# Mixing attention heads in two halves of the array's rows, and local attention on 8 x 16 query tiles

**Profiler page.** One profiled execution on the slowest core, in us unless ns is written; L12 is line 12 of the kernel. 1 busy time (PEld: TensorE's weight loads), 2 busy tenths in 40 slices (PEclk: granted clock), 3 DMA queues, 4 the chain that ended last, 5 costly groups with the idle time before them and its releaser, 6 DMA issues. The chain is left out here.

```text
span 17402.5 us, 328700 instructions
## 1 busy us (share of the span) xinstructions
PE 12215.3 (70%) x123156; PEld 8679.4 (50%) x123156; DVE 10625.9 (61%) x18618; ACT 5074.4 (29%) x9372; POOL 7572.8 (44%) x7580
## 2 busy tenths in 40 slices
PE   2323231644455228889888888886999999999987
PEld 1000000311111105777777777774588888888866
DVE  3666666566666643887877877785244444444444
ACT  0000000000000002444444444442255555555542
POOL 3777777677777732555555555552000000000000
PEclk8666665877777659999999999998999999999999
DMA  5334333433333332333333333333100000000010
GB/s 151 103 103 124 103 103 103 128 105 105 109 103 104 105 96 87 81 82 81 81 82 79 81 81 81 82 80 89 55 3 3 3 3 3 3 3 3 3 31 21
DMA packets 654345, 1238.62 MB, mean 71 GB/s; under 512 B 334002, under 2 KB 373810, under 8 KB 649196
## 3 DMA queue, kind: packets, MB, share of 16 engines
q0 software_dynamic: 360960, 994.30, 20.5%
q1 hardware_dynamic: 244480, 206.85, 4.0%
q10 hardware_dynamic: 47488, 17.32, 0.4%
HBM read 1135.97 MB, written 117.63 MB: 72 GB/s over the span
## 5 line engine op out<-in xcount | busy, mean ns | idle before, releaser
L1429 DVE TENSOR_REDUCE at_ntop<-at_p_s 128x1 f32<-128x1024 f32 x2060 | 2521.4, 1224 | 2919.3 <-PE at_p_s L1235 2811.1
L1249 PE MATMUL at_p_mix<-at_mixw,at_prob 128*128 128x128 f32 x32768 | 4140.0, 280 | 0.0
L1249 PEld LDWEIGHTS at_p_mix<-at_mixw,at_prob 128*128 128x128 f32 x32768 | 3997.3, 195 | 247.1 <-issue 17.6
L1378 ACT ACTIVATE at_att<-at_p_mix 128x512 f32<-128x512 f32 x4096 | 2412.8, 596 | 3966.2 <-PE at_p_mix L1249 3966.1
L1193 POOL DMA_INDIRECT at_G<-tab_b,at_idx x2368 | 2592.2, 1095 | 721.7 <-issue 721.7
L453 POOL DMA_INDIRECT db_G<-tab_b,db_idx x2368 | 2361.2, 997 | 779.2 <-issue 721.0
L1235 PE MATMUL at_p_s<-at_ksb,at_qt_h 128*128 128x512 f16 x8240 | 2182.1, 388 | 578.7 <-ACT at_prob L1367 522.9
L1367 ACT ACTIVATE at_prob<-at_p_s,at_bias 128x1024 f32<-128x1024 f32 x2060 | 2285.7, 1110 | 968.5 <-DVE at_bias L1430 968.1
L453 POOL DMA_INDIRECT da_G<-tab_a,da_idx x2176 | 2193.1, 1008 | 703.8 <-issue 663.4
L1275 PEld LDWEIGHTS at_p_net<-at_att,at_vsb 128*64 128x64 f32 x65536 | 2008.7, 140 | 322.4 <-issue 322.3
L1275 PE MATMUL at_p_net<-at_att,at_vsb 128*64 128x64 f32 x65536 | 2114.3, 225 | 0.0
(11 more groups left out here) (245 smaller groups left out, 12137.4 us busy)
## 6 DMA issues: line engine op xcount, KB each, us to landing
at_tapw<-in_l_tap_b POOLq DMA_DIRECT2D x320, 160.0 KB
db_G<-tab_b,db_idx POOLq DMA_INDIRECT x2368, 2.8
at_G<-tab_b,at_idx POOLq DMA_INDIRECT x2368
da_G<-tab_a,da_idx POOLq DMA_INDIRECT x2176, 2.8
at_tapw<-in_l_tap_b POOLq DMA_DIRECT2D x192, 128.0 KB
tab_b<-fimg SPq DMA_DIRECT2D x16, 1089.0 KB
xh<-gn_xout SPq DMA_DIRECT2D x8, 2048.0 KB, 6.3
v<-qkv_vs SPq DMA_DIRECT2D x16, 1024.0 KB, 4.6
```

The source lines that it names most:

```text
L1249: last = nc.tensor.matmul(p_mix[:, m % MIXB, t, :], prob[:, j % 2, keys:keys + PT], mixw[:, j % 2, keys // CH, :, :].rearrange("p h q -> p ...
L1378: nc.scalar.activation(att[:, j, m * MB:(m + 1) * MB, :, :].rearrange("p t h q -> p (t h q)"), p_mix[:, m % MIXB, :, :].rearrange("p t k - ...
L1429: step.link(nc.vector.tensor_reduce(ntop[:, parity, c:c + 1], p_s[:, c % 2, :], AX.X, ALU.max, negate=True))
```

**Old kernel.**

- three runs: 17387.83, 17396.09, 17399.43 us, median 17396.09
- profiled execution: 17404.14 us, its span 17402.5 us
- busy over the span: PE 70%, PEld 50%, DVE 61%, ACT 29%, POOL 44%
- first image's attention, 9000 to 10000 us: PE 887.4, PEld 709.9, DVE 801.0, ACT 460.5, POOL 573.3 us busy; granted clock 0.96
- second image's attention, 14000 to 15000 us: PE 984.4, PEld 805.5, DVE 474.8, ACT 543.0 us busy; granted clock 0.99
- last layer, loads of the query projection: the first at 17058.5 us, the last at 17395.2 us
- last layer, windows copied for its keys and values: the first at 16971.3 us, the last at 17050.3 us

**Reference program.**

```python
# layer 2: 8 heads of 16 channels, N = 4096 positions, values of 64 channels a head
att = jnp.einsum('bhnd,bhdm->bhnm', q, k) * SCALE
att = jnp.einsum('bhnm,gh->bgnm', att, w_th1) + b_th1[None, :, None, None]
att = jax.nn.softmax(att, axis=-1)
att = jnp.einsum('bhnm,gh->bgnm', att, w_th2) + b_th2[None, :, None, None]
net = jnp.einsum('bhnm,bhmd->bhnd', att, v)
...
return _conv1x1(jax.nn.relu(net), w_proj, b_proj)

# layer 3: each position attends to the 7 x 7 positions around it
win_k = local_windows(x2, KH, KW)
sim = jnp.einsum('nchw,knchw->nhwk', x1, win_k)
attn = jax.nn.softmax(sim, axis=-1)
win_v = local_windows(x3, KH, KW)
out = jnp.einsum('knchw,nhwk->nchw', win_v, attn)
```

**Patch.** Rows are ordered by two halves of 8 queries (x 8 heads = 64 rows). Each mix of a key tile becomes two matmuls, of 64 rows by 64 columns each, at array rows 0 and 64, with outputs in different PSUM banks; without side work there are three banks for them. The bias is added by ScalarE. The table's constant part is formed once, and the floor on the factor is no longer followed by a maximum with zero. The tap sets are dealt to the four units of a group as 3, 1, 1 and 3. The last layer takes tiles of 8 rows x 16 queries, against 15 rows of 22 keys in three chunks of 110; its residual comes in bands of 8 rows to four slots instead of all at once, and its scores are formed two tiles ahead.

```diff
     HEADS, QB, GQ = 8, 16, 64
     NJ = GQ // QB
     NPAIR = N // GQ // 2
     CH = 1024
     NCH = N // CH
-    MB = 4
-    NMB = N // PT // MB
-    MIXB = 2
+    ROWS = 2
+    QR = QB // ROWS
+    RP = P // ROWS
+    MB = N // PT // NCH
+    NUNIT = NCH * ROWS
+    MIXB = 2 if side else 3
...
-        own_query = r.sb("own_query", [P, HEADS, QB])
+        own_query = r.sb("own_query", [P, HEADS, QR])
         w2 = r.sb("w2", [P, HEADS])
-        wz = r.sb("wz", [P, NCH, HEADS])
-        mixw = r.sb("mixw", [P, 2, NCH, HEADS, QB])
+        head_w = r.sb("head_w", [P, HEADS, QR])
+        share = r.sb("share", [P, NCH])
+        mixw = r.sb("mixw", [P, 2, NCH, HEADS, QR])
...
+            SETS_OF = ((0, 1, 2), (3,), (4,), (5, 6, 7))
...
-            def mix(n, j, m, unguarded):
-
-                if m % 2 == 0:
-                    pe.wait_ge(exp_done, NCH * n + m // 2 + 1)
+            def mix(n, j, c, unguarded):
+
+                pe.wait_ge(exp_done, NCH * n + c + 1)
+                free = NUNIT * n + ROWS * (c + 1) - MIXB if c else NUNIT * n
                 if not unguarded:
-                    pe.wait_ge(mix_copied, NMB * n + m - MIXB + 1)
+                    pe.wait_ge(mix_copied, free)
                 for t in range(MB):
-                    keys = (m * MB + t) * PT
-                    last = nc.tensor.matmul(p_mix[:, m % MIXB, t, :], prob[:, j % 2, keys:keys + PT],
-                                            mixw[:, j % 2, keys // CH, :, :].rearrange("p h q -> p (h q)"),
-                                            start=True, stop=True)
-                last.then_inc(mix_done, 1)
+                    keys = c * CH + t * PT
+                    for rg in range(ROWS):
+                        rows = slice(rg * RP, rg * RP + RP)
+                        last = nc.tensor.matmul(p_mix[:, (ROWS * c + rg) % MIXB, t, :, :].rearrange("p h q -> p (h q)"),
+                                                prob[rows, j % 2, keys:keys + PT],
+                                                mixw[rows, j % 2, c, :, :].rearrange("p h q -> p (h q)"),
+                                                start=True, stop=True, tile_position=(rg * RP, 0))
+                        if t == MB - 1:
+                            last.then_inc(mix_done, 1)
...
+                act.wait_ge(chunk_top, NCH * n + c + 1)
+                nc.scalar.activation(bias[:, parity, c:c + 1], ntop[:, parity, c:c + 1], ACT.Identity,
+                                     bias=b1s[:, 0:1]).then_inc(bias_ready, 1)
...
-            def copy_mix(n, m, j):
-
-                act.wait_ge(mix_done, NMB * n + m + 1)
-                nc.scalar.activation(att[:, j, m * MB:(m + 1) * MB, :, :].rearrange("p t h q -> p (t h q)"),
-                                     p_mix[:, m % MIXB, :, :].rearrange("p t k -> p (t k)"), ACT.Copy).then_inc(mix_copied, 1)
+            def copy_mix(n, u, j):
+
+                act.wait_ge(mix_done, NUNIT * n + u + 1)
+                c, rg = divmod(u, ROWS)
+                nc.scalar.activation(att[:, j, c * MB:(c + 1) * MB, :, rg * QR:(rg + 1) * QR],
+                                     p_mix[:, u % MIXB, :, :, :], ACT.Copy).then_inc(mix_copied, 1)
...
-                step.link(nc.vector.tensor_reduce(ntop[:, parity, c:c + 1], p_s[:, c % 2, :], AX.X, ALU.max, negate=True))
-                nc.vector.tensor_tensor(bias[:, parity, c:c + 1], ntop[:, parity, c:c + 1], b1s[:, 0:1],
-                                        ALU.add).then_inc(bias_ready, 1)
-
-            def row_top(parity, step):
-
+                nc.vector.tensor_reduce(ntop[:, parity, c:c + 1], p_s[:, c % 2, :], AX.X, ALU.max,
+                                        negate=True).then_inc(chunk_top, 1)
...
-                step.link(nc.vector.tensor_scalar(fac[:, :], fac[:, :], PROB_FLOOR, 0.0, ALU.subtract, ALU.max))
                 step.link(nc.vector.tensor_tensor(z[:, :], fac[:, :], zs[:, parity, :], ALU.mult))
                 step.link(nc.vector.tensor_reduce(zt[:, :], z[:, :], AX.X, ALU.add))
                 step.link(nc.vector.reciprocal(zt[:, :], zt[:, :]))
-                step.link(nc.vector.scalar_tensor_tensor(wz[:, :, :], fac[:, :].unsqueeze(2).to_broadcast([P, NCH, HEADS]),
-                                                         zt[:, 0:1], w2[:, :].unsqueeze(1).to_broadcast([P, NCH, HEADS]),
-                                                         ALU.mult, ALU.mult))
-                shape = [P, NCH, HEADS, QB]
-                nc.vector.tensor_tensor(mixw[:, parity, :, :, :], own_query[:, :, :].unsqueeze(1).to_broadcast(shape),
-                                        wz[:, :, :].unsqueeze(3).to_broadcast(shape), ALU.mult).then_inc(mixw_ready, 1)
+                step.link(nc.vector.tensor_scalar(share[:, :], fac[:, :], PROB_FLOOR, zt[:, 0:1], ALU.subtract, ALU.mult))
+                table = head_w[:, :, :].rearrange("p h q -> p (h q)").unsqueeze(1).to_broadcast([P, NCH, RP])
+                nc.vector.tensor_tensor(mixw[:, parity, :, :, :].rearrange("p c h q -> p c (h q)"), table,
+                                        share[:, :].unsqueeze(2).to_broadcast([P, NCH, RP]), ALU.mult).then_inc(mixw_ready, 1)
...
+            step.link(nc.vector.tensor_tensor(head_w[:, :, :], own_query[:, :, :],
+                                              w2[:, :].unsqueeze(2).to_broadcast([P, HEADS, QR]), ALU.mult))
...
-                        a = 2 * (half * NJ + j)
+                        sets = [8 * half + k for k in SETS_OF[j]] if side else []
                         top(n + 1, (j + 1) % 2, 2, step)
                         if side:
-                            weigh(i, a, step)
-                            join_corners(a, step)
+                            weigh(i, sets[0], step)
+                            join_corners(sets[0], step)
                         top(n + 1, (j + 1) % 2, 3, step)
-                        row_top((j + 1) % 2, step)
+                        row_top(n + 1, (j + 1) % 2, step)
                         if j == 0:
                             dve.wait_ge(q_loaded, 16 * grp + 16)
                         queries(qg[:, j * QB:(j + 1) * QB], (j + 1) % 2, step)
                         if side:
-                            sum_taps(i, a, step)
+                            sum_taps(i, sets[0], step)
                         if j == 1 and not first:
                             rectify(grp - 1, step)
-                        if side:
-                            weigh(i, a + 1, step)
+                        if side and len(sets) > 1:
+                            weigh(i, sets[1], step)
+                            join_corners(sets[1], step)
                         top(n + 2, j % 2, 0, step)
                         weights(n + 1, (j + 1) % 2, step)
-                        if side:
-                            join_corners(a + 1, step)
-                            sum_taps(i, a + 1, step)
+                        if side and len(sets) > 1:
+                            sum_taps(i, sets[1], step)
+                            weigh(i, sets[2], step)
+                            join_corners(sets[2], step)
                         top(n + 2, j % 2, 1, step)
+                        if side and len(sets) > 1:
+                            sum_taps(i, sets[2], step)
...
-    CROWS = 7
-    CW = CROWS * WP
-    NCHUNK = B * WP // CROWS
-    KR = 2 + 2 * R
-    KEYS = KR * WP
-    TILES = B * NT
+    QH, QW = 8, 16
+    KW = QW + 2 * R
+    KC = 3
+    CROWS = 5
+    KROWS = KC * CROWS
+    CK = CROWS * KW
+    KEYS = KROWS * KW
+    ACROSS = HW // QW
+    BAND = QH * HW
+    BANDS = N // BAND
+    IN_IMAGE = ACROSS * BANDS
+    TILES = B * IN_IMAGE
+    COLS = 497
+    NCOL = 20
+    TOTAL = COLS * NCOL
+    SLOTS = 4
...
+                        act.wait_ge(x3_done, t + 1)
+                        act.sem_inc(waited_act, 1)
+                        nc.scalar.activation(win[:, s, :, :], window(xp, corner(t), KROWS, KW), ACT.Copy).then_inc(win_ready, 1)
...
+                with pe.Fori(0, NCOL // 2) as i:
                     for s in range(2):
                         k = 2 * i + s
-
-                        act.wait_ge(done, k + 1)
-                        act.sem_inc(waited_act, 1)
-                        nc.scalar.activation(win[:, s, :], xp[:, bass.ds(k * CW, CW)], ACT.Copy).then_inc(win_ready, 1)
-                        act.wait_ge(done, k + 3)
-                        act.sem_inc(waited_act, 1)
-                        nc.scalar.activation(x2[:, bass.ds(k * CW, CW)], p_2[:, s, 0:CW], ACT.Copy).then_inc(x2_copied, 1)
-
-            @block.tensor
-            def _(pe):
-                pe.sem_inc(done, 2)
-                pe.wait_ge(loaded, 32)
-                with pe.Fori(0, NCHUNK // 2) as i:
+                        pe.wait_ge(x2_copied, k + 1)
+                        nc.tensor.matmul(p_2[:, s, 0:COLS], w23[:, 0, :], xp[:, bass.ds(k * COLS, COLS)],
```

(128 more changed lines are left out.)

116 lines of the change are left out of this document (62 added, 54 removed).

**After the run.** Run time went up by 1.6%.

The changed kernel takes 17672.49 us (median of four runs, 17659.49 to 17692.55) against 17391.96 us for the kernel before on the same chip: ratio 1.0163, 95% interval 1.0145 to 1.0180. It is slower by 280 us; the forecast was 16710 us.

The account below looks back on a forecast made before the run. TensorE was taken to set the second image's time; in the first, TensorE and VectorE were both busy, with waits. Gains of 435 + 80 + 175 = 690 us from 17396 gave 16706, predicted as 16710 us, range 16200 to 17350.

Parts of the forecast that it names:

- The gain of a mix: Second image's attention: a pair of half matmuls takes 105 to 120 ns, not 124; 0.3 us a unit, 80 us gained.
- The changes of shape: Second image's attention: switching between array shapes gives back part of the gain from mixes; no size of its own.
- The first image: First image's attention: a unit takes 18.4 us in place of 20.1; 1.7 x 256 = 435 us gained.
- less VectorE work: First image's attention: VectorE loses four bias additions, one small operation, half the weight product: 1.2 of 16 us a unit.
- coinciding long blocks: First image's attention: tap sets move to blocks where TensorE has weighted values, so both engines' long blocks coincide; no separate size.
- The last layer: Last layer: a tile takes 2.8 us, not 5.3, 160 us less; an earlier start gives 15 more; 175 us.
- The strongest way to the other side: Mixes: halves' weight loads don't overlap, a pair takes 210 ns, kernel about 19400 us; slower overall was given 0.19.

**Why the prediction was wrong.**

The forecast was 16710 us, some 690 less than before; measured was 280 more. The main cause is the row halves: with the mixes put back on the full array of rows (and with them their full table and two banks) and the bias, the deal of the taps and the last layer as changed, the kernel took 17119 us against 17672, so they cost 554 us, while the other parts together gained 264. By stage of the profiled runs the halves cost 369 us in the second image's attention (5344 against 4975) and 202 us in the first's (5736 against 5534).

*The gain of a mix.* For the second image a unit was to take 0.3 us less; it took 1.5 more. The forecast put a pair of half matmuls at 105 to 120 ns in place of 124 ns, because a load of 128 stationary columns should take about 105 ns (estimated from the 192 and 139 ns of the earlier trace rows) and be left as the bound. That the load is the bound was right. With one half left out, a block of 8 key tiles kept its 2.00 us; with 64 stationary columns it fell to 1.15 us. In the means over 14000 to 15000 us a load of 128 columns took 192 ns with 128 rows (before) and 188 with 64 (changed), one of 64 columns 139 ns with 128 rows (before) and 134 with 64 (the kernel with 64 stationary columns). What failed is the size: the 124 ns were a mean that contained the gaps around the blocks. Within a block (1.95 us for 16 records, 0.28 the last one's own length) a full record already took (1.95 - 0.28)/15 = 111 ns, next to the 105 ns estimated for the load, and a pair takes (2.00 - 0.28)/15 = 115 ns. There was nothing to gain; 20 ns at most were forecast from a number that was no rate.

*The changes of shape.* They were named and charged to that gain, without a price. The trace before had the price: going from score to value products took 1.39 us from start to start, going from score to mix, without a change, 1.30. The halves put such a change on both sides of every mix: 3.34 us for a chunk without value products in place of 3.08. A turn of the loop (8 units, 32 chunks) grew from 138.1 to 150.0 us, and 5.6 of these 11.9 us lie in the 22 chunks in which no value products follow right on the score, so that score and mixes had one shape before. They include some 0.05 us a chunk by which the block of mixes itself is longer. The 9 chunks in which the shape changed before too cost 0.5 us more. With one half left out the step stayed at 3.33 us, so it isn't the number of matmuls.

*What the forecast didn't have at all.* The mixes are now 512 matmuls in a turn instead of 256, and at each jump back to the loop's start TensorE stood still for some 3.4 and 2.7 us (3.43 and 2.96 in the turn shown) in place of one stop of 2.2. From the start of the last mixes to the next score it was 8.2 us in place of 4.2, and the score and value products behind it, at a granted clock of 0.54 in the turn shown (0.70 before, in 14543.4 to 14549 us), took 6.3 us in place of 4.6: 5.7 of the 11.9 us. With that the turn is accounted for, and 31 turns of 11.9 us are the 368 us of the second image. Moving the loop by 24 instructions took the second stop away, and with it 102 us in the second image. In the changed kernel the larger instruction queue moves 21 packets of 16 KB in a turn, one of them in the second stop; after the move it is 20. Where in a packet the loop begins no run shows. The longer first stop goes with the number of mixes in the turn: over 13000 to 15900 us it is 2.0 to 2.8 us in the four kernels with 256 full-array mixes in a turn, 1.8 to 2.2 in the one with a single row half, also 256, and 3.0 to 4.0 in the three with 512. Why it is longer stays open.

*The first image.* For it 435 us of gain were forecast, from less VectorE work, coinciding long blocks and a cheaper mix: a unit was to take 18.4 us in place of 20.1. It took 20.2. The step that failed is this unit. TensorE alone was now busy 19.0 us in each (941 us of 1000 for 49.5 units), more than the whole unit was to last. And the forecast took the blocks of TensorE and VectorE to overlap almost perfectly: with the mixes on the full array TensorE was busy 17.8 us a unit and VectorE 15.2, and the unit took 19.8. VectorE's work did fall, by 1.0 us a unit (16.1 to 15.1) where 1.2 were forecast. With the mixes on the full array the image took 131 us less than before the change: about 99 of them from ScalarE's bias (with VectorE's bias put back they were gone), and the rest is within what one profiled run can tell. The deal of the taps moved nothing clear (17119 us with the uneven deal, 17143 with the even one). With three tap sets in a unit and two buffers for them, VectorE waited 72 us in 1000 for gathered corners, against 13 with the even deal, and 77 in place of 134 before its maxima over the scores: it gave back in the one wait what it won in the other.

*The last layer.* 175 us were forecast and 172 measured (431 to 259). Tiles of 8 by 16 queries did what the count of keys and records said.

*The strongest way to the other side* was that the weight loads of the two halves don't overlap, with 19400 us. They overlap, as the kernel with one half alone shows (2.00 us a block, as with both). The time ended on the slower side for another reason: the rival was looked for in the same term, and the costs of shape and loop weren't put against a gain that could be at most a few ns.

**What to carry to other kernels.**

Before splitting a matmul over row halves, ask what sets its time. Here each matmul had its own load of 128 stationary columns, and two halves with the same columns cost what the whole did, plus the changes of shape; a case in which streaming sets the time wasn't run. Take a rate from within a block of the timeline (first to last start, divided by the steps between), not from a group's busy time over its count, before hoping to beat it. And look once at where a long loop jumps back: a stop of 2.7 us there went with a shift of 24 instructions, and 31 turns of 3 us were 0.6% here.

**What the runs showed of the hardware.**

A change between the shapes 64x128 (rows by columns of the array) and 128x128 cost about 0.1 us each way, seen as 1.40 against 1.30 us from score to mix, and as 1.93 against 1.78 from mix to score, of which 0.05 is the longer block. It was the same with 16 and with 8 matmuls in the block.

At the jump back the clock follows the stop. The granted clock (PEclk, third from the right) of stretches before, in, right behind and after the stop, in the changed kernel:

```profile
14470.00:14484.00 14.00, 13.39 (x276) 11.19 (x274) 3.58 (x7) 5.71 (x13) 0.00 (x0) 1.00 0.04 9
14484.00:14490.00 6.00, 0.25 (x1) 0.21 (x2) 0.00 (x0) 1.90 (x5) 0.00 (x0) 0.61 0.01 3
14490.00:14496.00 6.00, 6.00 (x80) 4.21 (x80) 1.22 (x1) 0.00 (x0) 0.00 (x0) 0.54 0.01 3
14496.00:14510.00 14.00, 14.00 (x294) 11.87 (x290) 4.56 (x11) 5.13 (x11) 0.00 (x0) 1.00 0.01 2
```

In the stretch in which TensorE was idle the clock fell (0.61 on average), in the next, fully busy one it was 0.54, and then 1.00 again. The 80 records of value products took 3.94 us there and 2.55 in the next chunk: this stop cost more than its length.

Less work made the kernel slower. With the second row half left out, nothing was added and each block of mixes at full clock lasted as long (2.00 us), yet the first image's middle layers went from 5736 to 6116 us. The windows of 9000 to 10000 us (busy PE, PEld, DVE, ACT, POOL, then PEclk), changed kernel first, then the one with one half:

```profile
9000.00:10000.00 1000.00, 941.18 (x14311) 715.18 (x14310) 748.37 (x1282) 501.39 (x1044) 558.85 (x585) 0.94 0.30 81
```

```profile
9000.00:10000.00 1000.00, 947.59 (x10347) 710.29 (x10346) 695.21 (x1192) 467.77 (x973) 518.05 (x546) 0.87 0.28 75
```

The granted clock is 0.87 in place of 0.94, at nearly the same busy time. In the timeline a stop of 2.84 us at 9047 us is followed by mixes of 3.67 us instead of 2.00, at a granted clock of 0.51 (9049.7 to 9058 us; 1.00 in 9030 to 9046.8). In 14000 to 15000 us, the second image, both kernels have 0.97. This is one run, and that the missing half keeps the clock down is an inference from these rows.
